# First tile's values moved behind the second tile's first heads, its first groups in halves, function table loaded at once

## The chip, the cores and the metric

One Trainium2 chip, eight cores. Every core runs the same program on its own sequence of 2048 tokens of width 1024 with the same weights, and no core exchanges anything with another. The metric is the device time in microseconds of the slowest core; lower is better.

## What is computed

```python
def attn(src):                        # 8 heads of 128, blocks of 64 tokens
    q = (src @ Wq + bq).reshape(B, nb, 64, 8, 128)
    k = (src @ Wk + bk).reshape(B, nb, 64, 8, 128)
    v = (src @ Wv + bv).reshape(B, nb, 64, 8, 128)
    scores = einsum('bnqhd,bnkhd->bhnqk', q, k) * 128 ** (-0.5)
    out = einsum('bhnqk,bnkhd->bnqhd', softmax(scores), v)
    return out.reshape(B, S, D) @ Wo + bo

def ffn(x):
    y = square(relu(x @ W_fc.T)) @ W_proj.T
    ...                               # 5 steps of a spiking neuron driven by y
    return spikes / 5

x = x + attn(layernorm(x))
x = x + ffn(layernorm(x))
```

The input is (8, 2048, 1024) float32, one batch element per core. W_fc is (4096, 1024), W_proj (1024, 4096), the four attention weights (1024, 1024).

## The kernel before

The 2048 tokens of a core are four tiles of 512 tokens (index p or t), and each of those is four row blocks of 128 tokens (index i runs over all 16, and on to 32 for the second normalization). Everything that TensorE multiplies is bfloat16; activations stand transposed, with the model dimension on the partitions.

Five programs are written out by hand, one for each engine, and tied by semaphores. The order of each is the order of its Python loops. The main work of TensorE is a list of *groups*, each eight 128x512 matmuls that fill one of three PSUM banks `ps_m`: `("q", p, h)` and `("k", p, h)` for head h of tile p, `("v", p, tt, half)` for the values of 128 tokens and half of the columns, `("o", ...)` for the output projection, `("up", ...)` for the first feed-forward product. ScalarE empties the q, k and up groups (L433, L437, L440), VectorE the v and o groups (L559, L573).

`block_keys(b)` (L65) lists the groups of *block* b, for b from -1 to 3, and s is the place of a group in this list. Block -1 is tile 0's 16 q and k groups (q and k of head 0, then of head 1, and so on), then its 8 v groups. Block b from 0 to 2 is the same 24 groups of tile b+1, and between them runs, at fixed s, the attention of tile b: `scores` at even s below 16, the transposing of the probabilities `turn_p` at odd s from 3 to 17, `values` at odd s from 5 to 19. Block 3 is 21 up groups with the attention of tile 3. After each block from 0 on come the 8 o groups of tile b. Then the feed-forward part runs alone.

Normalization of row block i goes around three engines. VectorE takes the statistics (`ln_stats`, L516, L517, L519), ScalarE makes the reciprocal root by Ln and Exp (`ln_rstd`, L415 and L418), VectorE scales into `xn` (`ln_scale`, L526), TensorE transposes it in eight 128x128 pieces into the one PSUM tile `ps_t` (`turn_x`, L241), ScalarE copies that into `xnt` (`turn_copy`, L423). The second tile's row blocks 4 to 7 are done within block -1: `ln_unit` puts statistics, root, scaling and transposing of the first at s = 2, 3, 4 and 6, and each of the next ones 4 places later. Within one place s ScalarE first does `turn_copy`, then empties the group of this s, and then `ln_rstd`. The first q group of a tile waits until all four row blocks of the tile have been copied.

At the start row blocks 0 to 3 are normalized in the order statistics 0, statistics 1, scaling 0, statistics 2, scaling 1, statistics 3, scaling 2, scaling 3.

Loads: SyncE's queue brings x, the first four row blocks into `xr` and the next ones into two buffers `xl` (L733). The load of row block i from 6 on waits until the scaling of i-2 is done (L730). Row blocks 4 and 5 wait at L746 until the first piece of Wk has landed. After row block 7 comes `bo`, a broadcast. GpSimd's queue brings the weights in order, casting float32 to bfloat16: Wq and Wk alternately in eight pieces each (one per head, read 512 KB, written 256 KB), then Wv in two halves (read 2 MB each), then, when the first v group is done, Wo, and later Wfc and Wproj. L689 holds the first of them until row block 1 has landed.

Of the kernel before, what the change touches and what calls it, by code (L numbers as in the profile page):

```python
# [49 lines left out]

def qkv_keys(p):

    keys = []
    for h in range(8):
        keys += [("q", p, h), ("k", p, h)]
    return keys + [("v", p, tt, half) for half in range(2) for tt in range(4)]

EARLY_UP = 21


def block_keys(b):  # L65

    return qkv_keys(b + 1) if b < 3 else [("up", 0, fc) for fc in range(EARLY_UP)]


def main_order():  # L70
# [8 lines left out]
    return {k: n for n, k in enumerate(keys)}  # L79


def ln_unit(b, s, first):


    if b <= 2 and s >= first and (s - first) % 4 == 0 and (s - first) // 4 < 4:
        return 4 * (b + 2) + (s - first) // 4
    return None


LN_STATS, LN_RSTD, LN_SCALE, LN_TURN = 2, 3, 4, 6  # L90


def turn_order():

    keys = [("x", i) for i in range(4)]
    for b in range(-1, 4):
        for s in range(len(block_keys(b))):
            if (i := ln_unit(b, s, LN_TURN)) is not None:
                keys.append(("x", i))
            if b >= 0 and s % 2 == 1 and 3 <= s <= 17:  # L100
                keys.append(("pt", b, (s - 3) // 2))
    keys += [("x", i) for i in range(20, 32)]
    return {k: n for n, k in enumerate(keys)}


def build_nc():
# [20 lines left out]
    def at(name, offset, cols, dtype):  # L127
        return nc.alloc_sbuf_tensor_at(name, [128, cols], dtype, offset=base + offset)
# [37 lines left out]
    nmax = at("nmax", SMALL + 736, 4, F32)  # L166
    ssum = at("ssum", SMALL + 768, 4, F32)
    rsum = at("rsum", SMALL + 800, 4, F32)


    ps_m = [e(nc.psum_tensor(f"ps_m{i}", [128, 512], F32)) for i in range(3)]
# [58 lines left out]
    def tensor_program(E):  # L230
# [18 lines left out]
        def q_or_k(key):  # L249
            kind, p, h = key  # L250
            w_sb, loaded = (wq_sb, ld_wq) if kind == "q" else (wk_sb, ld_wk)
            if h == 0 and kind == "q":
                E.wait_ge(free_t, turn_no[("x", 4 * p + 3)] + 1)
            if p == 0:
                E.wait_ge(loaded[h], 16)
            main_free(key)
            for c in range(8):
                k0 = h * 1024 + c * 128
                m = E.matmul(bank(key)[:], w_sb[:, k0:k0 + 128],  # L259
                             xnt[p % 2][:, c * 512:(c + 1) * 512],  # L260
                             start=(c == 0), stop=(c == 7))
            m.then_inc(filled(key)[0], 1)

        def v_group(key):
            _, p, tt, half = key
# [102 lines left out]
                            h_sb[fc][:, tt * 128:(tt + 1) * 128],  # L368
                            w2_sb[fc // 4][:, k0:k0 + 512], start=(fc == 0), stop=(fc == 31))

        for i in range(4):
            turn_x(i)
        for b in range(-1, 4):
            for s, key in enumerate(block_keys(b)):
                if (i := ln_unit(b, s, LN_TURN)) is not None:
# [3 lines left out]
                if b >= 0 and s % 2 == 1 and 3 <= s <= 17:  # L379
                    turn_p(b, (s - 3) // 2)  # L380
                if b >= 0 and s % 2 == 1 and 5 <= s <= 19:
                    values(b, (s - 5) // 2)
                main(key)
            if b >= 0:
                for tt in range(4):
                    for half in range(2):
                        main(("o", b, tt, half))
# [22 lines left out]
    def scalar_program(E):  # L410
        def ln_rstd(i):
            E.wait_ge(ve_var, i + 1)
            if i == 0:
                E.wait_ge(ve_eps, 1)
            E.activation(lnv[i % 2][:], mv[i % 2][:, 1:2], ACT.Ln,  # L415
                         bias=eps_sb[:, 0:1]).then_inc(ac_ln, 1)
            E.wait_ge(ac_ln, i + 1)
            E.activation(rstd[i % 2][:], lnv[i % 2][:], ACT.Exp, scale=-0.5).then_inc(ac_rstd, 1)  # L418

        def turn_copy(i):  # L420
            E.wait_ge(full_t, turn_no[("x", i)] + 1)
            dst = ln_target(i)[:].rearrange("p (c t) -> p c t", c=8)
            E.copy(dst[:, :, (i % 4) * 128:(i % 4 + 1) * 128],  # L423
                   ps_t[:].rearrange("p (c t) -> p c t", c=8)).then_inc(free_t, 1)

        def main(key):
            E.wait_ge(*filled(key))
            if key[0] == "q":
                h = key[2]
                if key == ("q", 0, 0):  # L430
                    E.wait_ge(ve_bqs, 1)
                    E.wait_ge(ld_bias, 16)
                m = E.activation(q_sb[:, h * 512:(h + 1) * 512], bank(key)[:], ACT.Identity,  # L433
                                 bias=bqs_sb[:, h:h + 1], scale=DKS)
            elif key[0] == "k":
                h = key[2]
                m = E.activation(k_sb[:, h * 512:(h + 1) * 512], bank(key)[:], ACT.Identity,  # L437
                                 bias=bias_sb[:, 8 + h:9 + h])
            else:
                m = E.activation(h_sb[key[2]][:], bank(key)[:], ACT.Relu)  # L440
            m.then_inc(emptied(key)[0], 1)

        def exps(p, h):
            n = 8 * p + h
            E.wait_ge(free_s, n + 1)
            E.activation(e_sb[n % 2][:], e_sb[n % 2][:], ACT.Exp).then_inc(ac_exp, 1)

        def store_x2(p, tt):
            for half in range(2):
                E.wait_ge(*emptied(("o", p, tt, half)))  # L450
# [12 lines left out]
        ln_rstd(1)  # L463
        turn_copy(0)
        ln_rstd(2)
        turn_copy(1)
        ln_rstd(3)
        turn_copy(2)
        turn_copy(3)
        for b in range(-1, 4):  # L470
            for s, key in enumerate(block_keys(b)):
                if (i := ln_unit(b, s, LN_TURN)) is not None:
                    turn_copy(i)
                if b >= 0 and s % 2 == 1 and 5 <= s <= 19:
                    value_copy(b, (s - 5) // 2)
                if key[0] != "v":
                    main(key)
                if b >= 0 and s % 2 == 0 and s < 16:
                    exps(b, s // 2)
                if (i := ln_unit(b, s, LN_RSTD)) is not None:  # L480
                    ln_rstd(i)
            if b >= 0:
                for tt in range(4):
                    store_x2(b, tt)
        for fc in range(EARLY_UP, 32):
            main(("up", 0, fc))
        for t in range(4):
            if t > 0:
                for fc in range(32):
                    main(("up", t, fc))  # L490
            if t < 3:
                i = 20 + 4 * t
                ln_rstd(i)
                ln_rstd(i + 1)
                turn_copy(i)
                ln_rstd(i + 2)
                turn_copy(i + 1)
                ln_rstd(i + 3)
                turn_copy(i + 2)
                turn_copy(i + 3)  # L500


    def vector_program(E):
# [108 lines left out]
        ln_scale(3)  # L612
        for b in range(-1, 4):
            keys = block_keys(b)
            added = {}
            for s, key in enumerate(keys):
                if b >= 0 and s % 2 == 0 and s < 16:
                    softmax_shift(b, s // 2)
                if b >= 0 and s % 2 == 1 and 3 <= s <= 17:
                    p_copy(b, (s - 3) // 2)  # L620
# [48 lines left out]
    def gpsimd_program(E):  # L669
# [53 lines left out]
    def sync_program(E):  # L723
# [129 lines left out]
```

## Time and profile before

| | us |
|---|---|
| median of 3 runs | 741.18 |
| lowest, highest | 739.16, 878.29 |
| profiled execution, device time | 740.5 |
| its slowest core (7), first to last instruction | 739.0 |
| its fastest core (6) | 730.7 |

The rows further down are from that profiled execution. "Page core" is core 7, the slowest. Its page shows TensorE busy for 709.6 us (96%), VectorE 368.7, ScalarE 195.9, GpSimd 26.6. In a row of a timeline the first number is the start in us from the core's first instruction, the second the length, then engine, line, operation, output and inputs, shapes and count; brackets hold the engine's idle time before it and what ended it.

### The profile page before, as it was taken

The numbers are of one execution on the slowest core, as the hardware profiler recorded it, in microseconds if no ns is written. First come the engines' busy times: TensorE is split into PE (matmuls) and PEld (weight loads), VectorE is DVE, ScalarE is ACT, GpSimd is POOL, SyncE is SP. The second block draws the span as 40 slices with busy tenths as digits, with TensorE's granted clock in tenths as the row PEclk, the third lists the DMA queues.
The fourth block names the chain that finished last, engine by engine and source line by source line (L and its number), as shares of the span: only waits on it lengthen the run. The fifth ranks groups of instructions, "written<-read, shape, count | busy, mean of one in ns | idle before, by whom it ended". The sixth has DMA issues, their size and how long they took to land.

```text
span 739.0 us, 10891 instructions; the slowest of 8 cores (730.7 to 739.0 us)
## 1 busy us (share of the span) xinstructions
PE 709.6 (96%) x3904; PEld 330.7 (45%) x3904; DVE 368.7 (50%) x632; ACT 195.9 (27%) x353; POOL 26.6 (4%) x53
## 2 busy tenths in 40 slices
PE   1979999999999999999999999999999999999996
PEld 1433454444445444444444444444444444444442
DVE  4222766565576556633656224556223656321357
ACT  3340561263056024312201332111332110332000
POOL 5000000000001000000000000000000000000000
PEclk9998999999999999999999999999999999999998
DMA  7999144257218999479321101221101121100001
GB/s 162 197 199 201 39 116 103 97 136 208 106 40 235 175 205 246 108 201 226 99 74 59 56 1 57 81 92 57 58 1 43 51 81 57 58 0 2 28 29 57
DMA packets 18771, 74.63 MB, mean 101 GB/s; under 512 B 2208, under 2 KB 2208, under 8 KB 16288
## 3 DMA queue, kind: packets, MB, share of 16 engines
q0 software_dynamic: 6768, 31.46, 22.3%
q1 hardware_dynamic: 9504, 34.08, 14.1%
q10 hardware_dynamic: 2448, 8.40, 2.9%
q8 instruction: 33, 0.54, 0.3%
q14 instruction: 18, 0.15, 0.1%
HBM read 82.33 MB, written 16.78 MB: 134 GB/s over the span
## 4 chain that ended last, share of the span: by engine, by line
PE 91%; DMA 6%; POOL 1%; DVE 1%; issue 0%; SPq 0%; DVEq 0%; POOLq 0%
PE ps_m L298 30%; PE ps_y L367 30%; PE ps_m L259 12%; PE ps_m L271 8%; PE ps_m L285 7%; DMA wv_sb<-Wv 5%; PE ps_t L241 2%; PE ps_y L320 1%; PE ps_y L348 1%; DMA xr<-x 1%; POOL wq_sb L671 1%; POOL wk_sb L671 1%; PE ps_t L332 0%; DVE acc_sb L588 0%; DVE acc_sb L585 0%
## 5 line engine op out<-in xcount | busy, mean ns | idle before, releaser
L298 PE MATMUL ps_m<-xn2t,w_sb 128*128 128x512 bf16 x1024 | 224.6, 379 | 0.0
L367 PE MATMUL ps_y<-w_sb,h_sb 128*128 128x512 bf16 x1024 | 223.6, 379 | 0.0
L367 PEld LDWEIGHTS ps_y<-w_sb,h_sb 128*128 128x128 bf16 x1024 | 99.7, 98 | 118.0
L298 PEld LDWEIGHTS ps_m<-xn2t,w_sb 128*128 128x128 bf16 x1024 | 98.9, 98 | 117.5
L440 ACT ACTIVATE h_sb<-ps_m 128x512 bf16<-128x512 f32 x128 | 76.5, 598 | 240.7 <-PE ps_m L298 240.7
L578 DVE TENSOR_TENSOR h_sb<-h_sb 128x512 bf16<-128x512 bf16 x128 | 53.4, 424 | 122.2 <-ACT h_sb L440 122.2
L588 DVE SCALAR_TENSOR_TENSOR acc_sb<-ps_y,acc_sb 128x1024 bf16<-128x1024 f32 (+1 forms) x68 | 79.0, 1162 | 7.1
L271 PE MATMUL ps_m<-wv_sb,xnt 128*128 128x512 bf16 x256 | 59.8, 390 | 5.7 <-DMA wv_sb<-Wv 5.7
L259 PE MATMUL ps_m<-xnt,wq_sb 128*128 128x512 bf16 x256 | 62.4, 388 | 1.4 <-ACT xnt L423 1.4
L259 PE MATMUL ps_m<-xnt,wk_sb 128*128 128x512 bf16 x256 | 60.8, 380 | 0.0
L585 DVE TENSOR_SCALAR acc_sb<-ps_y 128x1024 bf16<-128x1024 f32 (+1 forms) x17 | 19.8, 1163 | 82.0 <-PE ps_y L367 81.9
L285 PE MATMUL ps_m<-wo_sb,attn_sb 128*128 128x512 bf16 x256 | 55.9, 379 | 0.0
L433 ACT ACTIVATE q_sb<-ps_m,bqs_sb 128x512 bf16<-128x512 f32 x32 | 22.1, 689 | 88.5 <-PE ps_m L259 88.5
L271 PEld LDWEIGHTS ps_m<-wv_sb,xnt 128*128 128x128 bf16 x256 | 24.8, 100 | 35.8 <-issue 9.2
L285 PEld LDWEIGHTS ps_m<-wo_sb,attn_sb 128*128 128x128 bf16 x256 | 25.1, 98 | 30.2
L423 ACT COPY xn2t<-ps_t 128x1024 bf16<-128x1024 bf16 x16 | 16.2, 1012 | 79.4 <-PE ps_t L241 79.4
L573 DVE TENSOR_TENSOR xr<-ps_m,xr 128x512 f32<-128x512 f32 x32 | 22.1, 691 | 29.5 <-PE ps_m L285 29.5
L559 DVE CAST v_sb<-ps_m 128x512 bf16<-128x512 f32 x32 | 22.0, 689 | 28.1 <-PE ps_m L271 28.1
L241 PE MATMUL ps_t<-ident,xn 128*128 128x128 bf16 x256 | 21.1, 230 | 15.0 <-DVE xn L526 11.3
L259 PEld LDWEIGHTS ps_m<-xnt,wk_sb 128*128 128x128 bf16 x256 | 23.5, 98 | 26.6 <-issue 0.8
L259 PEld LDWEIGHTS ps_m<-xnt,wq_sb 128*128 128x128 bf16 x256 | 23.2, 99 | 27.1 <-issue 3.3
L516 DVE BATCH_NORM_STATS2 stat<-xl 128x6 f32<-128x512 f32 x28 | 19.2, 685 | 28.7 <-DMA xl<-x 28.7
(43 smaller groups left out, 347.9 us busy)
## 6 DMA issues: line engine op xcount, KB each, us to landing
xr<-x SPq DMA_DIRECT2D x32, 512.0 KB, 6.4
xl<-x SPq DMA_DIRECT2D x28, 512.0 KB, 4.8
w_sb<-Wfc POOLq DMA_DIRECT2D x8, 1024.0 KB, 11.8
x<-xr ACTq DMA_DIRECT2D x16, 512.0 KB, 3.2
w_sb<-Wpr POOLq DMA_DIRECT2D x8, 1024.0 KB, 29.6
out<-xr POOLq DMA_DIRECT2D x12, 512.0 KB, 2.9
wq_sb<-Wq POOLq DMA_DIRECT2D x8, 256.0 KB, 17.4
wk_sb<-Wk POOLq DMA_DIRECT2D x8, 256.0 KB, 19.0
```

Source lines behind the costliest of these rows:

```text
L241: m = E.transpose(ps_t[:, c * 128:(c + 1) * 128], xn[i % 2][:, c * 128:(c + 1) * 128], ident[:])
L259: m = E.matmul(bank(key)[:], w_sb[:, k0:k0 + 128], xnt[p % 2][:, c * 512:(c + 1) * 512], start=(c == 0), stop=(c == 7))
L271: m = E.matmul(bank(key)[:], xnt[p % 2][:, c * 512 + tt * 128:c * 512 + (tt + 1) * 128], wv_sb[:, k0:k0 + 512], start=(c == 0), stop=(c == 7))
L285: m = E.matmul(bank(key)[:], attn_sb[:, h * 512 + tt * 128:h * 512 + (tt + 1) * 128], wo_sb[:, k0:k0 + 512], start=(h == 0), stop=(h == 7))
L298: m = E.matmul(bank(key)[:], w1_sb[fc // 4][:, k0:k0 + 128], xn2t[t % 2][:, c * 512:(c + 1) * 512], start=(c == 0), stop=(c == 7))
L367: return E.matmul(ps_y[tt % 2][:, half * 512:(half + 1) * 512], h_sb[fc][:, tt * 128:(tt + 1) * 128], w2_sb[fc // 4][:, k0:k0 + 512], star ...
L433: m = E.activation(q_sb[:, h * 512:(h + 1) * 512], bank(key)[:], ACT.Identity, bias=bqs_sb[:, h:h + 1], scale=DKS)
L440: m = E.activation(h_sb[key[2]][:], bank(key)[:], ACT.Relu)
L559: E.tensor_copy(v_sb[:, v0:v0 + 512], bank(key)[:]).then_inc(emptied(key)[0], 1)
L573: E.tensor_tensor(xr[tt][:, hs], bank(key)[:], xr[tt][:, hs], ALU.add).then_inc(emptied(key)[0], 1)
L578: E.tensor_tensor(h_sb[fc][:], h_sb[fc][:], h_sb[fc][:], ALU.mult).then_inc(ve_sq, 1)
L588: m = E.scalar_tensor_tensor(acc, y, level, acc, ALU.is_gt, ALU.add)
```

## The change

- Block -1 has only the 16 q and k groups. Tile 0's 8 v groups move into block 0, after the q and k groups of tile 1's heads 0 to 3, and before those of heads 4 to 7; block 0 has 32 groups.
- In block 0 `turn_p` runs at s = 11, 13, ... 25 and `values` two places later; `scores` stays.
- Row blocks 4 to 7 in block -1: statistics at s = 3, 6, 9, 12, root one place, scaling two and transposing three places later (so 6, 9, 12, 15; before 6, 10, 14, 18, with root at 3, 7, 11, 15). Row blocks 8 to 11 in block 0: statistics at s = 14, 18, 22, 26, transposing at 18, 22, 26, 30. Blocks 1 and 2 as before.
- At the start, the first three groups (q head 0, k head 0, q head 1) are done in two halves of 256 tokens: first halves as soon as row blocks 0 and 1 are in place, between the transposes of row blocks 2 and 3, second halves after row block 3's copy.
- The order of VectorE at the start: statistics 0, scaling 0, statistics 1, scaling 1, statistics 2, statistics 3, scaling 2, scaling 3.
- ScalarE does an Ln on a constant first, before it waits for the first statistics.
- The weight loads wait for row block 0 and not for row block 1. Row block 5's load waits for Wk's second piece.

```diff
 def block_keys(b):
-    return qkv_keys(b + 1) if b < 3 else [("up", 0, fc) for fc in range(EARLY_UP)]
+    if b == -1:
+        return qk_keys(0)
+    if b == 0:
+        return qk_keys(1, range(4)) + v_keys(0) + qk_keys(1, range(4, 8)) + v_keys(1)
+    if b < 3:
+        return qk_keys(b + 1) + v_keys(b + 1)
+    return [("up", 0, fc) for fc in range(EARLY_UP)]
+
+def turn_p_head(b, s):
+    h = (s - (11 if b == 0 else 3)) // 2
+    return h if b >= 0 and s % 2 == 1 and 0 <= h < 8 else None
+
+HALVED = 3
...
-LN_STATS, LN_RSTD, LN_SCALE, LN_TURN = 2, 3, 4, 6
+LN_STATS, LN_RSTD, LN_SCALE = 0, 1, 2
+
+def ln_unit(b, s, step):
+    first, apart = {-1: (3, 3), 0: (14, 4)}.get(b, (2, 4))
+    n, rest = divmod(s - first - step, apart)
+    return 4 * (b + 2) + n if b <= 2 and rest == 0 and 0 <= n < 4 else None
+
+def ln_turn(b, s):
+    return ln_unit(b, s, 3 if b == -1 else 4)
...
+        def q_or_k_half(key, half):
+            kind, _, h = key
+            w_sb, loaded = (wq_sb, ld_wq) if kind == "q" else (wk_sb, ld_wk)
+            if half == 0:
+                E.wait_ge(loaded[h], 16)
+            if key == ("q", 0, 0):
+                E.wait_ge(free_t, turn_no[("x", 2 * half + 1)] + 1)
+            for c in range(8):
+                k0 = h * 1024 + c * 128
+                t0 = c * 512 + half * 256
+                m = E.matmul(bank(key)[:, half * 256:(half + 1) * 256], w_sb[:, k0:k0 + 128],
+                             xnt[0][:, t0:t0 + 256], start=(c == 0), stop=(c == 7))
+            return m
...
-        for i in range(4):
-            turn_x(i)
+        turn_x(0)
+        turn_x(1)
+        for s, key in enumerate(block_keys(-1)[:HALVED]):
+            q_or_k_half(key, 0)
+            if s < 2:
+                turn_x(2 + s)
...
-                main(key)
+                if b == -1 and s < HALVED:
+                    q_or_k_half(key, 1).then_inc(filled(key)[0], 1)
+                else:
+                    main(key)
...
+        E.wait_ge(ve_eps, 1)
+        E.activation(table_sb[:], eps_sb[:], ACT.Ln)
         ln_rstd(0)
+        turn_copy(0)
         ln_rstd(1)
-        turn_copy(0)
+        turn_copy(1)
         ln_rstd(2)
-        turn_copy(1)
         ln_rstd(3)
         turn_copy(2)
         turn_copy(3)
...
         ln_stats(0)
+        ln_scale(0)
         ln_stats(1)
-        ln_scale(0)
+        ln_scale(1)
         ln_stats(2)
-        ln_scale(1)
         ln_stats(3)
         ln_scale(2)
+        ln_scale(3)
...
-        E.wait_ge(ld_xr[1], 16)
+        E.wait_ge(ld_xr[0], 16)
...
         E.wait_ge(ld_wk[0], 16)
-        for i in range(4, 8):
+        xl_load(4)
+        E.wait_ge(ld_wk[1], 16)
+        for i in range(5, 8):
             xl_load(i)
```

## Rows read from the trace of the kernel before

**Rows 1.** All cores: span in us and mean granted TensorE clock.

```profile
core 1: 733.9 us, clock 0.997
core 3: 738.4 us, clock 0.996
core 7: 739.0 us, clock 0.992
```

**Rows 2.** Timeline of the page core, start to the fourth group.

```profile
6.23 0.69 DVE L516 BATCH_NORM_STATS2 stat<-xr 128x6 f32<-128x512 f32 x1 [5.04 <-DMA xr<-x]
...
7.96 1.28 ACT L415 ACT_TABLE_LOAD   x1 [7.96 <-DVE mv L519]
...
9.23 0.73 POOL L671 DMA_DIRECT2D wq_sb<-Wq  x1 [7.19 <-DMA xr<-x]
...
11.29 1.01 PE L241 MATMUL ps_t<-ident,xn 128*128 128x128 bf16 x8 [11.29 <-DVE xn L526]
...
18.07 1.01 PE L241 MATMUL ps_t<-ident,xn 128*128 128x128 bf16 x8 [1.25 <-ACT xnt L423]
...
20.43 3.57 PE L259 MATMUL ps_m<-xnt,wq_sb 128*128 128x512 bf16 x8 [1.35 <-ACT xnt L423]
...
27.39 1.89 PE L259 MATMUL ps_m<-xnt,wk_sb 128*128 128x512 bf16 x8
```

**Rows 3.** Timeline of core 0: row block 7's statistics, scaling and transposing.

```profile
50.42 0.69 DVE L516 BATCH_NORM_STATS2 stat<-xl 128x6 f32<-128x512 f32 x1 [5.31 <-DMA xl<-x]
...
52.88 0.81 DVE L526 TENSOR_SCALAR xn<-xl,mv,rstd 128x1024 bf16<-128x1024 f32 x1 [0.86 <-ACT rstd L418]
...
53.94 0.61 PE L241 MATMUL ps_t<-ident,xn 128*128 128x128 bf16 x8 [0.28 <-DVE xn L526]
```

**Rows 4.** Timeline of the page core: groups s = 4 to 6 and row block 4.

```profile
29.12 1.89 PE L259 MATMUL ps_m<-xnt,wq_sb 128*128 128x512 bf16 x8
...
29.38 0.69 ACT L437 ACTIVATE k_sb<-ps_m,bias_sb 128x512 bf16<-128x512 f32 x1 [1.04 <-PE ps_m L259]
...
30.72 0.81 DVE L526 TENSOR_SCALAR xn<-xl,mv,rstd 128x1024 bf16<-128x1024 f32 x1 [1.32 <-ACT rstd L418]
...
32.57 0.61 PE L241 MATMUL ps_t<-ident,xn 128*128 128x128 bf16 x8
...
33.02 1.89 PE L259 MATMUL ps_m<-xnt,wq_sb 128*128 128x512 bf16 x8
```

**Rows 5.** Tile view of xl, page core: the loads of row blocks 6 and 7.

```profile
L733 SPq DMA_DIRECT2D xl<-x x2: 328/328/328, 31.6 to 39.0; - x2
...
DMA to landing us min/median/max: 9.0/11.0/13.1
```

**Rows 6.** DMA view, page core, 26 to 29 us: queue, packets, MB, share of 16 engines.

```profile
q1 hardware_dynamic: 145, 0.53, 48.2%
```

**Rows 7.** DMA view, page core, 47 to 50 us, when Wv's halves load.

```profile
q0 software_dynamic: 52, 0.41, 81.2%
q1 hardware_dynamic: 52, 0.18, 22.1%
```

**Rows 8.** Tile view of wk_sb, page core: last of 16 Wq and Wk loads.

```profile
L671 POOL DMA_DIRECT2D wk_sb<-Wk x1: 557/557/557, 17.9 to 17.9; - x1
...
DMA to landing us min/median/max: 30.5/30.5/30.5
```

**Rows 9.** Timeline of the page core: first v group, first scores of block 0.

```profile
57.06 5.85 PE L271 MATMUL ps_m<-wv_sb,xnt 128*128 128x512 bf16 x16 [5.72 <-DMA wv_sb<-Wv]
...
73.64 0.33 PE L320 MATMUL ps_y<-k_sb,q_sb 128*64 128x64 bf16 x8
```

**Rows 10.** Timeline of core 1: first statistics, first scores of block 0.

```profile
7.21 0.69 DVE L516 BATCH_NORM_STATS2 stat<-xr 128x6 f32<-128x512 f32 x1 [6.01 <-DMA xr<-x]
...
68.45 0.33 PE L320 MATMUL ps_y<-k_sb,q_sb 128*64 128x64 bf16 x8
```

**Rows 11.** Timeline of core 3: first two v groups.

```profile
57.23 5.16 PE L271 MATMUL ps_m<-wv_sb,xnt 128*128 128x512 bf16 x16 [4.49 <-DMA wv_sb<-Wv]
```

More of the change, by code:

```diff
@@ L48, in spike_levels, with qk_keys, v_keys, values_head @@
     return levels
[L53 to L58, printed above, removed]
+def qk_keys(p, heads=range(8)):
+    return [(kind, p, h) for h in heads for kind in "qk"]
+def v_keys(p):
+    return [("v", p, tt, half) for half in range(2) for tt in range(4)]
 EARLY_UP = 21
 def block_keys(b):
-    return qkv_keys(b + 1) if b < 3 else [("up", 0, fc) for fc in range(EARLY_UP)]
+    if b == -1:
[8 more added lines that the diff above has]
+    return h if b >= 0 and s % 2 == 1 and 0 <= h < 8 else None
+def values_head(b, s):
+    return turn_p_head(b, s - 2)
+HALVED = 3
 def main_order():
@@ L79, in main_order @@
     return {k: n for n, k in enumerate(keys)}
[L82 to L87, printed above, removed]
-LN_STATS, LN_RSTD, LN_SCALE, LN_TURN = 2, 3, 4, 6
+LN_STATS, LN_RSTD, LN_SCALE = 0, 1, 2
[5 more added lines that the diff above has]
+    return ln_unit(b, s, 3 if b == -1 else 4)
 def turn_order():
@@ L97, in turn_order @@
         for s in range(len(block_keys(b))):
-            if (i := ln_unit(b, s, LN_TURN)) is not None:
+            if (i := ln_turn(b, s)) is not None:
                 keys.append(("x", i))
-            if b >= 0 and s % 2 == 1 and 3 <= s <= 17:
-                keys.append(("pt", b, (s - 3) // 2))
+            if (h := turn_p_head(b, s)) is not None:
+                keys.append(("pt", b, h))
     keys += [("x", i) for i in range(20, 32)]
@@ L168, in build_nc @@
     rsum = at("rsum", SMALL + 800, 4, F32)
+    table_sb = at("table_sb", SMALL + 832, 1, F32)
     ps_m = [e(nc.psum_tensor(f"ps_m{i}", [128, 512], F32)) for i in range(3)]
@@ L369, in down_step @@
                             w2_sb[fc // 4][:, k0:k0 + 512], start=(fc == 0), stop=(fc == 31))
-        for i in range(4):
-            turn_x(i)
+        turn_x(0)
[4 more added lines that the diff above has]
+                turn_x(2 + s)
         for b in range(-1, 4):
             for s, key in enumerate(block_keys(b)):
-                if (i := ln_unit(b, s, LN_TURN)) is not None:
+                if (i := ln_turn(b, s)) is not None:
                     turn_x(i)
@@ L378, in tensor_program @@
                     scores(b, s // 2)
[L379 to L382, printed above, removed]
-                main(key)
+                if (h := turn_p_head(b, s)) is not None:
+                    turn_p(b, h)
+                if (h := values_head(b, s)) is not None:
+                    values(b, h)
+                if b == -1 and s < HALVED:
+                    q_or_k_half(key, 1).then_inc(filled(key)[0], 1)
+                else:
+                    main(key)
             if b >= 0:
@@ L412, in ln_rstd @@
             E.wait_ge(ve_var, i + 1)
-            if i == 0:
-                E.wait_ge(ve_eps, 1)
             E.activation(lnv[i % 2][:], mv[i % 2][:, 1:2], ACT.Ln,
@@ L471, in scalar_program @@
             for s, key in enumerate(block_keys(b)):
-                if (i := ln_unit(b, s, LN_TURN)) is not None:
+                if (i := ln_turn(b, s)) is not None:
                     turn_copy(i)
-                if b >= 0 and s % 2 == 1 and 5 <= s <= 19:
-                    value_copy(b, (s - 5) // 2)
+                if (h := values_head(b, s)) is not None:
+                    value_copy(b, h)
                 if key[0] != "v":
@@ L603, in vector_program @@
         ln_stats(0)
+        ln_scale(0)
         ln_stats(1)
-        ln_scale(0)
+        ln_scale(1)
         ln_stats(2)
-        ln_scale(1)
         ln_stats(3)
         ln_scale(2)
+        ln_scale(3)
         E.wait_ge(ld_bias, 16)
         E.tensor_single_scalar(bqs_sb[:], bias_sb[:, 0:8], DKS, ALU.mult).then_inc(ve_bqs, 1)
-        ln_scale(3)
         for b in range(-1, 4):
@@ L618, in vector_program @@
                     softmax_shift(b, s // 2)
-                if b >= 0 and s % 2 == 1 and 3 <= s <= 17:
-                    p_copy(b, (s - 3) // 2)
+                if (h := turn_p_head(b, s)) is not None:
+                    p_copy(b, h)
                 if b >= 0 and s % 2 == 1 and s < 16:
```

## Prediction, made before the changed kernel was run

> **What bounds the kernel now.** I read the page first: TensorE is busy for 96% of the span, so only what stands between its groups can be won. The list of waits, restricted to TensorE, then shows that all of its waits on the page core lie before 58 us: the first transposes (11.29 us), the gaps while row blocks 0 to 3 go round (row 18.07 shows one of 1.25), and one of 5.72 us for Wv [rows 2, 9]. After block 0's first scores nothing waits. I therefore ask for one number per core: when block 0 begins. The rest of the span, 739.0 − 73.64 = 665.4 us on the page core and 733.9 − 68.45 = 665.45 on core 1 [rows 1, 9, 10], is the same on both, and the change leaves its work as it is. The 8 v groups that now come before block 0 move behind its start; a group takes 29.12 − 27.39 = 1.73 us [rows 2, 4], so they are 13.8 us. A core gains what block 0's start moves ahead of 59.8 us (page core, 73.64 − 13.8) or of 54.65 (core 1, 68.45 − 13.8). The metric is the slowest core. Cores 7 and 3 are slowest today, because they waited 5.72 and 4.49 us for Wv and then ran part of 16 matmuls at the lower clock: 5.85 and 5.16 us, where two groups at the full clock take about 3.6 (2 × 1.73 and the last one's tail) [rows 1, 4, 9, 11]. Core 1 had hardly such a wait. So a change that cures that wait helps the slow cores, and what it costs shows on core 1.
>
> **Start.** Before: statistics at 6.23, first transposes 11.29 [rows 2]. In between lie the table load, 1.28 us, which the new dummy Ln takes while ScalarE has nothing else to do (its cover is the wait for x), and row block 1's statistics, which stood ahead of scaling 0. Without both, statistics to transposes takes what it took on core 0: 53.94 − 50.42 = 3.52 us [rows 3]. New: 6.23 + 3.5 = 9.75. Row block 1 follows when scaling 0 has gone: statistics to scaling 2.46, scaling about 0.8 [rows 3], so transposes at 9.75 + 3.25 = 13.0. From transposes to the first group it was 20.43 − 18.07 = 2.36 us [rows 2]; the first half group starts at 15.4. At the lower clock (1.2 GHz; the first group took 3.57 us for 8 matmuls where 8 later take 1.73) a half takes 1.7, the transposes 0.95 and the next half 1.7: transposes 3 at 19.7. The third half runs under their copy, which is done 2.1 us after the transposes begin (2.36 less what the higher clock saves), at 21.8. Three second halves of 0.86 us: the fourth group starts at 24.4, before at 27.39. **3.0 us earlier**, 18.2 us after the first statistics. Splitting costs nothing more: 24 extra matmuls and weight loads ride under matmuls of 256 columns (0.108 us), since even 8 of 128 columns with their loads cost only 33.02 − 32.57 = 0.45 us [rows 4]. The first Wq piece was issued at 9.23 on row block 1's landing; now it is issued some 2.4 us earlier, as the first row block lands at 6.2, and should be there by 15.4. Core 1's first statistics come at 7.21 [rows 10]: fourth group at 25.4.
>
> The Trainium skill (ScalarE: Activation LUTs, section What ACT_TABLE_LOAD costs) counts a drain of 1.38 us beside the load of 1.28. By it the dummy Ln saves 2.7 us instead of the 1.3 I see; the rows of before hold no such drain, as Ln follows the load at once, and my chain, taken from a normalization without a load, needs neither.
>
> **Row blocks 4 to 7 in block -1.** Here the change adds a wait. ScalarE makes the root right after emptying the group one place after the statistics. In the row, that group (s = 3) ends at 29.12, ScalarE empties it at 29.38, scaling starts at 30.72 and takes 0.81 [rows 4], and the transposes can follow 0.25 us later (53.94 − 52.88 − 0.81) [rows 3]: 2.66 us after the group's end. Before, two groups (3.45 us) lay between, and TensorE never noticed. Now one does, 1.73 us. TensorE waits 0.93 us at each of s = 6, 9, 12 and 15, and behind it wait all later groups: 3.7 us, which eats the 3.0 of the start. Three groups, a turn and a wait make 3 × 1.73 + 0.45 + 0.93 = 6.57 us. Counted from the fourth group's start S: transposes 4 at S + 3.45 + 2.66 = S + 6.1, 5 at S + 12.7, 7 at S + 25.8, block 0 at S + 25.8 + 0.45 + 1.73 = S + 28.0, if x is there.
>
> **Row block 7.** Its load is issued when scaling 5 is done, at S + 12.55. Before, this load (issued 39.0) took 13.1 us, that of row block 6 (issued 31.6) 9.0 [rows 5]. The reason is in the queues: beside Wq and Wk pieces SyncE's queue moved 145 packets in 3 us; beside Wv's, whose packets are 8 KB (0.41 MB in 52), it moved 52, packet for packet with the other queue [rows 6, 7]. A row block is 128 packets. In the new kernel the load is issued 2.0 us earlier (36.95 for 39.0), and Wv comes earlier too, as the weights start 2.4 us earlier, though they must share with x then, so by perhaps 1.5. The load meets Wv almost as before. Bounds: 9.0 and 13.1 us; I take 11.5, nearer to 13.1. From landing to transposes are 3.55 us [rows 3], so transposes 7 are at S + 12.55 + 11.5 + 3.55 = S + 27.6, 1.8 us late; any load over 9.7 us is late. TensorE then stands 2.7 us. A wait of 4.49 us was followed by 1.5 us lost at the lower clock [rows 11]; this one may cost anything from nothing to that, and being well shorter I take 0.3. Block 0 starts at S + 27.6 + 2.2 + 0.3 = **S + 30.1**.
>
> [...]
>
> **What is moved at no cost.** The v groups' wait for Wv goes: it ended at 57.06 [rows 9], and the groups now start 8 groups and 4 scores after 54.5, near 69; 12 us of cover. Wq and Wk: the last piece lands at 17.9 + 30.5 = 48.4 even unmoved [rows 8]; its group would start at S + 28 = 52.5. GpSimd's load of Wo waits for the first v group and so comes some 10 us later than before; between it and the first o group lie 23 groups, 40 us, more than the 30.5 of the slowest load [rows 8]. In block 0 row blocks 8 to 11 keep two groups between root and transposes. `turn_p` and `values` come 8 places later, with the same spacing.
>
> **Sum.** Page core: S = 24.4, block 0 at 54.5, 5.3 us ahead of 59.8: 733.7. Core 1: S = 25.4, block 0 at 55.5, 0.85 us behind 54.65: 734.75, the slowest. Around the span lie 740.5 − 739.0 = 1.5 us. **Forecast 736.3 us**, 4.2 below the profiled execution, which itself is 0.7 below the median of 741.18. Core 3 should do as core 7.
>
> **Rivals.**
> - *Row block 7 in time.* If it loads in 9.7 us or less, as row block 6 did, only the four waits of 0.93 remain: core 1 starts block 0 at 53.4, 1.25 ahead: 732.65 + 1.5 = **734.2**. For it: each us that the load gains on Wv counts nearly threefold, by the packet rates. Against: row block 7 took 13.1 us and is moved by little. Chance 0.25.
> - *Nothing waits.* Should the chain root, scaling, transposes fit in one group, 3.7 us more are won: core 1 at 49.7, **730.5**. Against it stand the durations of rows 4. Chance 0.05.
> - *Slower.* Row block 7's load falls wholly among Wv's packets and takes 15 us. Transposes 7 are 5.3 us late, TensorE stands 6.2 us and then loses about 2.3 us at the lower clock (2.2 within 16 matmuls after 5.72 [rows 9]): block 0 on core 1 at 25.4 + 12.55 + 15 + 3.55 + 2.2 + 2.3 = 61.0, **741.8**. It ends above 740.5 from a load of about 14.2 us on. Chance 0.14.
> - *The start gains less.* The weights now compete with row blocks 2 and 3; if these or the first Wk piece come 2 us late, all moves by 2: **738.3**. Chance 0.1.
>
> **Numbers.** Forecast case 0.46. The range 732.5 to 740.5 leaves out the second rival and nearly all of the slower one, together below 0.2. A difference of 2%, about what a measurement of this kernel can tell from no change, is 15 us, and there are hardly 12 us of waits and lower clock before block 0 that could be won on any core: faster by over 2% 0.01, slower by over 2% 0.02, within 2% 0.97.
>
> **What the changed profile would show.** Fourth group near 24.4 us on a core whose first statistics are at 6.2. Four gaps of about 0.9 us ahead of the transposes at s = 6, 9, 12, 15, released by the scaling, the last one near 2.7. The load of row block 7 at 11.5 us. No wait for Wv. Spans of the eight cores close together, 732 to 735, with the even cores of before no faster or slower by up to 2 us. I am wrong if TensorE waits in block 0 or for a Wq or Wk piece, if the gaps at s = 6 to 12 are absent, or if a core's remainder after block 0's start, plus 13.8 us, is not 679.2.

## The result, and the profile after

The changed kernel takes 740.7 us (median of 21 runs), the kernel before 738.6 in the runs beside it. The ratio is 1.0037, with a 95% interval of 1.0028 to 1.0046: slower by 0.3 to 0.5%, some 2.7 us. The forecast was 736.3, in a range up to 740.5. The sign was wrong. The prediction also took 2% for about the smallest difference that a measurement of this kernel can tell from none; the interval here is 0.1% either way.

The profiled execution of the changed kernel has core 0 as its slowest, with a span of 739.1 us. Here are four of its cores (span and mean granted TensorE clock), then the stretch of core 0, the page core, that the argument turned on:

```profile
core 0: 739.1 us, clock 0.993
core 1: 736.0 us, clock 0.993
...
core 5: 734.9 us, clock 0.995
...
core 7: 738.8 us, clock 0.994
```

```profile
7.26 0.69 DVE L570 BATCH_NORM_STATS2 stat<-xr 128x6 f32<-128x512 f32 x1 [6.08 <-DMA xr<-x]
...
10.38 0.69 DVE L570 BATCH_NORM_STATS2 stat<-xr 128x6 f32<-128x512 f32 x1
...
11.83 1.01 ACT L474 COPY xnt<-ps_t 128x1024 bf16<-128x1024 bf16 x1 [2.28 <-PE ps_t L272]
12.74 0.30 ACT L466 ACTIVATE lnv<-mv,eps_sb 128x1 f32<-128x1 f32 x1
...
25.94 1.89 PE L290 MATMUL ps_m<-xnt,wk_sb 128*128 128x512 bf16 x8
...
32.05 0.61 PE L272 MATMUL ps_t<-ident,xn 128*128 128x128 bf16 x8 [0.77 <-DVE xn L580]
...
38.62 0.61 PE L272 MATMUL ps_t<-ident,xn 128*128 128x128 bf16 x8 [0.77 <-DVE xn L580]
...
45.17 0.61 PE L272 MATMUL ps_t<-ident,xn 128*128 128x128 bf16 x8 [0.77 <-DVE xn L580]
...
55.65 1.01 PE L272 MATMUL ps_t<-ident,xn 128*128 128x128 bf16 x8 [4.68 <-DVE xn L580]
56.45 3.62 PE L290 MATMUL ps_m<-xnt,wk_sb 128*128 128x512 bf16 x8
60.00 0.37 PE L366 MATMUL ps_y<-k_sb,q_sb 128*64 128x64 bf16 x8
```

Read it from below. Block 0's first scores are at 60.00; the rest of the span is 739.1 − 60.0 = 679.1 us. The prediction had 679.2 for that remainder (665.4 and the 13.8 of the moved groups), so nothing was won or lost behind that point on this core, and its whole result lies before it. The three waits of 0.77 us ahead of the transposes at s = 6, 9 and 12 are there, and at s = 15 a wait of 4.68 (3.7 to 5.2 on the eight cores). The group behind this wait takes 3.62 us where its neighbours take 1.89: from 55.65 to 60.00 the granted clock is 0.50, which is the lower level of 1.2 GHz. The chain of work that ended last (start, length) names what was late, and the tile view of `xl` gives the load of row block 7 as issued at 38.4:

```profile
38.44 13.60 DMA xl<-x
```

```profile
L787 SPq DMA_DIRECT2D xl<-x x1: 327/327/327, 38.4 to 38.4; - x1
...
DMA to landing us min/median/max: 13.6/13.6/13.6
```

The DMA view from 44 to 47 us (queue, packets, MB, share of 16 engines; q0 is GpSimd's queue, q1 SyncE's) is as in [rows 7]:

```profile
q0 software_dynamic: 53, 0.43, 86.2%
q1 hardware_dynamic: 47, 0.19, 18.1%
```

Row block 7's load took 13.6 us, among Wv's 8 KB packets. The first line of the DMA view from the load's issue to its landing lets one count them: packets in all, less those under 8 KB.

```profile
DMA packets 668, 2.71 MB, mean 199 GB/s; under 512 B 84, under 2 KB 84, under 8 KB 484
```

Of these 184 two belong to the queue that fetches instructions, so 182 packets of Wv started while this load was under way. TensorE has no wait on any core for Wq, Wk or Wv any more.

### The profile page after: what moved, and what is told of

Same layout as the page of the kernel before. It is cut to its first block, busy times and chain, and to the rows that moved or that the text cites. A ratio compares the mean times of both kernels' runs of the same rounds, so it can differ in the third digit from the quotient of the medians.

```text
span 739.1 us, 10942 instructions; the slowest of 8 cores (734.9 to 739.1 us)
## 1 busy us (share of the span) xinstructions
PE 710.1 (96%) x3928; PEld 333.5 (45%) x3928; DVE 367.4 (50%) x632; ACT 196.6 (27%) x354; POOL 26.8 (4%) x53
## 3 DMA queue, kind: packets, MB, share of 16 engines
q1 hardware_dynamic: 9504, 34.08, 14.2%
## 4 chain that ended last, share of the span: by engine, by line
PE 94%; DMA 3%; DVE 2%; issue 1%; ACT 1%; DVEq 0%; ACTq 0%; SPq 0%
PE ps_m L344 30%; PE ps_y L413 30%; PE ps_m L290 13%; PE ps_m L317 8%; PE ps_m L331 7%; PE ps_t L272 2%; DMA xl<-x 2%; PE ps_y L366 1%; PE ps_m L306 1%; PE ps_y L394 1%; DMA xr<-x 1%; DVE xn L580 1%; PE ps_t L378 0%; DVE acc_sb L642 0%; ACT lnv L466 0%
## 5 line engine op out<-in xcount | busy, mean ns | idle before, releaser
L290 PE MATMUL ps_m<-xnt,wq_sb 128*128 128x512 bf16 x240 | 56.9, 380 | 0.0
L580 DVE TENSOR_SCALAR xn<-xl,mv,rstd 128x1024 bf16<-128x1024 f32 x28 | 22.6, 811 | 24.5 <-ACT rstd L469 23.8
L290 PEld LDWEIGHTS ps_m<-xnt,wq_sb 128*128 128x128 bf16 x240 | 21.7, 98 | 23.5
```

The lines of the kernel that those rows point to most:

```text
L290: m = E.matmul(bank(key)[:], w_sb[:, k0:k0 + 128], xnt[p % 2][:, c * 512:(c + 1) * 512], start=(c == 0), stop=(c == 7))
L580: E.tensor_scalar(xn[i % 2][:], src[:], mv[i % 2][:, 0:1], rstd[i % 2][:, 0:1], ALU.subtract, ALU.mult).then_inc(ve_xn, 1)
```

## Experiments

The theory after the result: the move of the v groups made block 0 wait for row block 7, which loads too slowly because it meets Wv; behind that wait the clock is low. The rivals: the loss is in the moved groups, in the short waits of 0.77 us, in bo, or simply in full DMA engines. Ratios are to the kernel before, run beside each (its medians 737.2 to 738.6 us); where two variants were run beside different ones, the difference of their ratios is the fairer comparison than that of their medians.

**Issue the load earlier.** Row blocks 6 and 7 get buffers of their own.

```diff
+    xe = [at(f"xe_{i}", W1A + 4096 * i, 1024, F32) for i in range(2)]
...
+            if i in (6, 7):
+                E.dma_start(out=xe[i % 2][:], in_=rows(x_h, i)).then_inc(ld_xe[i % 2], 16)
+                return
```

> The changed kernel with row blocks 6 and 7 in two buffers of their own (in the space of the first Wfc piece, empty until then), so that both loads are issued right behind row block 5's and not when scalings 4 and 5 are done. Theory (row block 7's load comes late among Wv's packets; TensorE stands 4.0 to 4.7 us and then runs a turn and a group at the lower clock): the long gap ahead of the transposes at s = 15 shrinks to the 0.77 us of the other three, the lost clock goes too, block 0's first scores come 28.0 us after the fourth group's start instead of 34.1, and the time falls from 740.7 to about 735, 0.5% below the kernel before. Rival A (the loss is in the moved groups or in block 0): the gap shrinks, but the time stays near 740. Rival B (the DMA engines are simply full, an earlier issue does not land earlier, or makes Wq and Wk late): a wait of 3 us or more appears elsewhere before block 0 and the time stays within 1 us of 740.7.

Measured 734.9 us, ratio 0.9952 (0.9935 to 0.9969). On its page core, core 6:

```profile
51.39 0.61 PE L276 MATMUL ps_t<-ident,xn 128*128 128x128 bf16 x8 [0.77 <-DVE xn L584]
51.84 1.89 PE L294 MATMUL ps_m<-xnt,wk_sb 128*128 128x512 bf16 x8
53.66 0.33 PE L370 MATMUL ps_y<-k_sb,q_sb 128*64 128x64 bf16 x8
```

The long wait is 0.77 us, the group 1.89, and 5.8 us are back (6.3 by the ratios). Rival A falls. Rival B shows in small: on this core TensorE waited once for a Wq piece, 0.9 us, and on four others 0.5 to 1.6 for a Wq or Wk piece, as 2.5 MB of x and bo were now issued early and Wk's last piece landed at 47.0 us on the mean of eight cores, 43.8 in the whole change. The load itself was no shorter: with two others of its queue ahead of it, it took 14.1 to 16.1 us, without a single packet of Wv, and landed at 34.5 us on the mean, 16 us earlier than in the whole change.

**Make Wv's packets small.**

```diff
-            w_load(wv_sb[:, half * 4096:(half + 1) * 4096], wv_h[half], ld_wv[half])
+            for c in range(4):
+                w_load(wv_sb[:, half * 4096 + c * 1024:half * 4096 + (c + 1) * 1024],
+                       wv_h[half][:, c * 1024:(c + 1) * 1024], ld_wv[half])
```

> The changed kernel with Wv loaded in eight pieces of 1024 columns (4 KB read and 2 KB written per partition) in place of two of 4096. Nothing else moves. Theory (the queues are served packet for packet, and Wv's large packets starve SyncE's queue): row block 7 lands in 9 to 10 us and not 13 to 13.6, packets of SyncE's queue beside Wv rise from about 52 to over 100 in 3 us, and the time falls to about 735. Rival (the load is slow because of the broadcast of bo behind it or because the engines are full): still 12 to 14 us and a time within 1 us of 740.7.

Measured 734.8 us, ratio 0.9947 (0.9929 to 0.9965). Row block 7 on the page core, core 5, and the queues from 44 to 47 us, while it loads:

```profile
L789 SPq DMA_DIRECT2D xl<-x x1: 328/328/328, 37.8 to 37.8; - x1
...
DMA to landing us min/median/max: 9.3/9.3/9.3
```

```profile
q1 hardware_dynamic: 136, 0.49, 60.0%
q0 software_dynamic: 138, 0.25, 54.1%
```

The load is issued at 37.8, nearly where it was, and lands in 9.3 us and not 13.6 (8.7 to 9.8 on the eight cores, 12.6 to 14.1 before the edit). Only the form of another load changed. GpSimd's packets are 1.8 KB on the mean instead of 8, and SyncE's queue moves 136 packets in 3 us, as expected, where it moved 47. The engines as a whole moved nearly the same, 199 GB/s during the one load and 213 during the other; what changed is the division: 1.93 MB of the weights went by during the load on core 0 of the whole change, 1.04 MB here. So the slowness is Wv's packets and not a lack of bandwidth alone.

**Take bo out of the way.** It is issued after row blocks 8 and 9.

```diff
-        E.dma_start(out=bo_sb[:], in_=bass.AP(bo_h.tensor, 0, [[0, 128], [1, 1024]])).then_inc(ld_bo, 16)
         xl_load(8)
         xl_load(9)
+        E.dma_start(out=bo_sb[:], in_=bass.AP(bo_h.tensor, 0, [[0, 128], [1, 1024]])).then_inc(ld_bo, 16)
```

> The changed kernel with the broadcast of bo issued after row blocks 8 and 9 and not right after row block 7. If bo, which is read 128 times from one place, slows row block 7's load, this lands in about 9 us and the time falls by 4 to 6 us. Theory (Wv's packets are the reason, bo only stands behind in the same queue): row block 7 still takes 12.5 to 13.6 us and the time stays within 0.7 us of 740.7.

Measured 740.2 us, ratio 1.0026 (1.0012 to 1.0040); row block 7 took 13.7 us on the page core, 13.4 on the mean. bo stands behind it in the same queue; taking it away did nothing for the load, and the time cannot be told from that of the whole change.

**Keep the clock.**

```diff
+                    if i == 7:
+                        for c in range(18):
+                            E.matmul(ps_y[1][:, 0:512], wq_sb[:, 0:128], xnt[0][:, 0:512],
+                                     start=True, stop=True)
                     turn_x(i)
```

> The changed kernel with 18 extra 128x512 matmuls (3.9 us, on data that is there, into a PSUM tile not yet in use) just ahead of the transposes at s = 15. Row block 7 is as late as before, so only the clock changes. Theory (of the 6 us lost there, about 2 are the lower clock after the wait): the transposes take 0.6 us and the group 1.9, not 1.0 and 3.6, block 0 starts about 2 us earlier, time about 738.6. Rival (the wait alone costs, the clock would fall anyway or the extra work delays the transposes): within 0.5 us of 740.7 or above.

Measured 738.4 us, ratio 0.9998 (0.9983 to 1.0014), 2.3 us below the whole change by the medians, 2.9 by the ratios. Page core, core 6:

```profile
50.11 4.05 PE L428 MATMUL ps_y<-xnt,wq_sb 128*128 128x512 bf16 x18
56.58 0.61 PE L272 MATMUL ps_t<-ident,xn 128*128 128x128 bf16 x8 [2.42 <-DVE xn L584]
57.02 1.89 PE L290 MATMUL ps_m<-xnt,wk_sb 128*128 128x512 bf16 x8
```

The row block is as late as before (its load took 12.3 to 15.2 us on the eight cores, 15.2 on this one), but transposes and group run at the full clock: 0.61 and 1.89 us, and 2.3 from the transposes to block 0 on every core. So the 6 us are two terms: some 4 of waiting, some 2 of clock behind it. Useless matmuls won the second.

**The short waits.** Statistics, root and scaling of row blocks 4 to 7 one place earlier, transposes where they are.

```diff
-    first, apart = {-1: (3, 3), 0: (14, 4)}.get(b, (2, 4))
+    first, apart = {-1: (2, 3), 0: (14, 4)}.get(b, (2, 4))
...
-    return ln_unit(b, s, 3 if b == -1 else 4)
+    return ln_unit(b, s, 4)
```

> The changed kernel with statistics of row blocks 4 to 7 one place earlier (s = 2, 5, 8, 11, root and scaling too, transposes where they are), so that two groups lie between root and transposes. Theory: the three waits of 0.77 us at s = 6, 9, 12 vanish. The load of row block 7 is issued 2.7 us earlier but still meets Wv and takes 12 to 13.5 us, so TensorE waits at s = 15 as long as before and the clock still falls: time 737.5 to 739, 2 to 3 us below the whole change. Rival (these waits cost nothing of their own, since row block 7 decides anyway): within 0.7 us of 740.7.

Measured 732.8 us, ratio 0.9947 (0.9928 to 0.9965). That is 8 us below the whole change by the medians and 6.6 by the ratios, as the kernel before ran 1.4 us faster in this series; theory had 2 to 3 and the rival none. Both were wrong. The reason is a second effect of the same edit. Page core, core 1:

```profile
L787 SPq DMA_DIRECT2D xl<-x x1: 327/327/327, 34.8 to 34.8; - x1
...
DMA to landing us min/median/max: 8.7/8.7/8.7
```

```profile
48.04 1.89 PE L290 MATMUL ps_m<-xnt,wq_sb 128*128 128x512 bf16 x8 [2.35 <-DMA wq_sb<-Wq]
```

Scaling 5 is done earlier, so row block 7's load is issued 9.8 us after the fourth group (24.97) and not 12.5, gets through before Wv (two of its packets) and takes 8.7 us. Three waits of 0.77, the long wait and the clock go together on seven cores (0.4 and 0.6 us are left on two of them); on core 3 the load met 35 of Wv's packets, took 10.8 us and cost 1.7 us of waiting. What is late next are the last Wq and Wk pieces, up to 2.4 us.

**The halves of the change.** The part at the start alone (v groups in block -1, row blocks 4 to 7 at their old places):

```diff
-    if b == -1:
-        return qk_keys(0)
-    if b == 0:
-        return qk_keys(1, range(4)) + v_keys(0) + qk_keys(1, range(4, 8)) + v_keys(1)
...
-    h = (s - (11 if b == 0 else 3)) // 2
+    h = (s - 3) // 2
...
-    first, apart = {-1: (3, 3), 0: (14, 4)}.get(b, (2, 4))
+    first, apart = 2, 4
```

> The part at the start alone: half groups, VectorE's and ScalarE's new order, the early Ln, the weights released by row block 0, row block 5's load behind Wk's second piece. The 8 v groups stay in block -1 and row blocks 4 to 7 keep their places (transposes at s = 6, 10, 14, 18). Theory: the fourth group starts 18.2 to 18.7 us after the first statistics (before 21.2), TensorE has no waits of 0.77, but it reaches the v groups 2.5 to 3 us earlier while Wv lands only 1 to 2 us earlier, so most of this gain is waited away: the Wv wait grows on every core, to 3 to 7 us, with the lower clock behind it. Time 735.5 to 738.5, against 738.3 before and 740.7 for the whole change. Rival (the start is worth its 2.5 to 3 us whole): 735.5 or less with a Wv wait no longer than before.

Measured 740.0 us, ratio 1.0038 (1.0024 to 1.0052): slower, outside my span. Page core, core 6:

```profile
48.22 1.89 PE L286 MATMUL ps_m<-xnt,wk_sb 128*128 128x512 bf16 x8 [1.53 <-DMA wk_sb<-Wk]
57.45 5.40 PE L313 MATMUL ps_m<-wv_sb,xnt 128*128 128x512 bf16 x16 [7.34 <-DMA wv_sb<-Wv]
```

TensorE waited for Wv on all eight cores, 5.5 to 7.3 us; before, only cores 3 and 7 waited long. The first half of Wv landed at 52.6 to 57.2 us (mean 54.7), before at 48.9 to 57.0 (mean 52.0), although its loads were issued 2.9 us earlier on the mean. The x loads come earlier there too (row block 7 at 36.0 on this core, 39.0 in [rows 5]) and take their share ahead of Wv; that this is why Wv lands later was not tested by itself.

The move alone, with the start as before (whole groups, old order, weights on row block 1, table when needed; only row block 5's load stays behind Wk's second piece):

```diff
-HALVED = 3
+HALVED = 0
...
-        E.wait_ge(ld_xr[0], 16)
+        E.wait_ge(ld_xr[1], 16)
```

> The move alone: v groups into block 0 and row blocks 4 to 7 three places apart, with the start as before (whole groups, weights released by row block 1, table loaded when needed). Theory (the late row block 7 and the four waits belong to the move, 34 us from the fourth group to block 0, 679.2 us after it): the fourth group comes at 27.4 to 29 us on the slow cores, block 0 at 61.5 to 63, and the time is 742 to 744.5, 2 to 3.5 us above the whole change. Rival (the early weights of the new start bring Wv forward and make row block 7 late): with the old start it lands in 9 to 11 us and the time is 738 or less.

Measured 743.5 us, ratio 1.0086 (1.0070 to 1.0102), as expected. Core 1, slowest beside core 4:

```profile
57.04 1.01 PE L272 MATMUL ps_t<-ident,xn 128*128 128x128 bf16 x8 [3.83 <-DVE xn L575]
61.40 0.44 PE L366 MATMUL ps_y<-k_sb,q_sb 128*64 128x64 bf16 x8
```

Row block 7's load took 12.5 to 13.6 us on the eight cores, so the late row block comes with the move and is there without the early weights. On cores 3, 5 and 6 already row block 6 was late, by 2.0 to 3.5 us. Each half alone makes the kernel slower, by 2.8 and 6.3 us; together it is 2.7. Read together with the waits above: the start brings TensorE forward, and the move takes away the wait for Wv in which that gain would end.

**Weights released by row block 1 again**, in the whole change.

```diff
-        E.wait_ge(ld_xr[0], 16)
+        E.wait_ge(ld_xr[1], 16)
```

> The changed kernel with one thing undone: the weight loads wait again for row block 1, not for row block 0, so they are issued about 2.5 us later. Theory (the DMA engines are full from 10 us on, so an earlier issue did not bring Wk's last piece in earlier; what decides is how many of row block 7's packets meet Wv): Wk's last piece lands within 1 us of where it did (43.8 us on the mean over cores), TensorE has no new wait on wq_sb or wk_sb, the first row blocks land no later, and the time is 739 to 741. Rival (the early release brings the weights 2 us forward, as the prediction had it): they land 2 us later now, Wv too, and row block 7, meeting Wv later, lands in 11 us or less, so that the time falls to 736 to 738.

Measured 739.6 us, ratio 1.0019 (0.9998 to 1.0040): by time no difference from the whole change can be claimed. The trace decides more. Wk's last piece landed at 47.1 us on the mean of eight cores, 43.8 in the whole change, so my expectation of 1 us was wrong and the early release does bring the weights 3 us forward. Row block 7 loaded in 11.7 us on the mean, where the whole change has 13.2, but it was mixed: 8.0 to 14.1. The rival is half right. Core 1, then core 4:

```profile
L787 SPq DMA_DIRECT2D xl<-x x1: 328/328/328, 36.8 to 36.8; - x1
...
DMA to landing us min/median/max: 8.0/8.0/8.0
```

```profile
L787 SPq DMA_DIRECT2D xl<-x x1: 328/328/328, 35.6 to 35.6; - x1
...
DMA to landing us min/median/max: 14.1/14.1/14.1
```

Core 1 ended at 731.5 us, the best of the eight, core 4 at 737.4. The same load, issued within 1.2 us, takes 8 or 14 us. From 41 to 44 us the queues of core 1, then those of core 4, show why:

```profile
q0 software_dynamic: 133, 0.24, 52.8%
q1 hardware_dynamic: 129, 0.48, 48.8%
```

```profile
q0 software_dynamic: 92, 0.34, 67.3%
q1 hardware_dynamic: 86, 0.31, 29.5%
```

On core 1 the other queue still holds pieces of Wq and Wk (1.8 KB a packet), and SyncE's queue moves 0.48 MB; on core 4 Wv's packets stand among them (3.7 KB on the mean), and it moves 0.31. When Wk's last piece lands is no measure of this: 13.0 us after the load's issue on core 1, 12.0 on core 4. The number of Wv's packets is one. From issue to landing, core 1 and then core 4:

```profile
DMA packets 751, 1.80 MB, mean 224 GB/s; under 512 B 85, under 2 KB 85, under 8 KB 749
```

```profile
DMA packets 873, 2.76 MB, mean 196 GB/s; under 512 B 100, under 2 KB 100, under 8 KB 761
```

Without the instruction queue's, two each, that is none on core 1 and 110 on core 4. The packet records give the same for every core; the means of eight cores in the runs that load Wv in two halves and issue row block 7 from `xl`:

| run | first Wv packet after the load's issue, us | Wv packets met | load, us |
|---|---|---|---|
| p2_move_only | 0.3 | 198 | 13.0 |
| before | 1.6 | 180 | 13.1 |
| whole change | 2.6 | 153 | 13.2 |
| p1_start_only | 4.1 | 93 | 12.2 |
| u1_weights_after_row1 | 5.1 | 79 | 11.7 |
| e11_two_bo (below) | 6.9 | 33 | 9.2 |
| t1_two_groups | 8.4 | 7 | 9.0 |

Single cores follow the same line: 8.0 to 9.5 us with up to 17 of these packets, 9.7 to 11.2 with 35 to 63, 11.1 to 14.1 with 75 to 115, and 12.3 to 15.2 from 133 to 224, with no further rise.

**Combinations.** The first has three edits: small Wv loads, two groups between root and transposes, and at the start statistics 1 ahead of scaling 0 (ScalarE's root 1 ahead of copy 0).

> The changed kernel with three edits: Wv in eight pieces, two groups between root and transposes as in the run before this one, and at the start statistics of row block 1 ahead of scaling 0 again (with the table already loaded). Theory: row block 7 lands in 9 us, no wait is longer than 0.5 us between the fourth group and block 0, which comes about 25 us after the fourth group (34.1 in the whole change), and the fourth group 17.9 us after the first statistics (18.7): time 731 to 732.5, 0.9% below the kernel before. Rival (with TensorE 3 us faster through this stretch the Wq and Wk pieces become late in their turn): waits of 0.5 us or more on wq_sb or wk_sb and a time of 733 to 735.

Measured 732.1 us, ratio 0.9931 (0.9917 to 0.9946). The rival came in part: waits of 0.4 to 2.0 us each for the last Wq and Wk pieces on five of eight cores, yet the time is in the first span. The start did not do what was expected: the fourth group came 17.9 to 18.9 us after the first statistics, 18.3 on the mean of eight cores, where 17.9 was expected and the whole change has 18.0 to 18.7 and 18.5. bo, 512 KB, runs ahead of these pieces, so it was moved behind row blocks 8 and 9, first without and then with small Wv loads, both with two groups between root and transposes:

> The changed kernel with two groups between root and transposes (as in the run t1_two_groups, 732.8 us) and the broadcast of bo issued after row blocks 8 and 9. Theory (in t1_two_groups the next thing late are the last Wq and Wk pieces, by 1.2 to 2.4 us, because x and bo were moved ahead of them): without bo's 512 KB ahead of them these waits shrink by 1 us or more, and the time falls to 731 to 732. Rival (the x loads alone make them late): waits and time as in t1_two_groups, within 0.5 us of 732.8.

Measured 732.9 us, ratio 0.9927 (0.9909 to 0.9945). The waits for Wq and Wk were gone on every core, but on its slowest, core 1, TensorE waited some 3 us for scalings again, and row block 7 took 11.7 us there (35.7 to 47.4): it met Wv once more (95 packets). By its time this run is the rival's (within 0.5 us of 732.8); by its trace the first half of the theory held and won nothing that the time shows.

> As e11_two_bo, with Wv in eight pieces too. Theory: with row block 7 in time by its earlier issue, Wv's packet size decides nothing any more; time as e11_two_bo within 0.7 us, 731 to 732.5. If small packets still pay, 730 or less.

Measured 730.8 us, ratio 0.9901 (0.9882 to 0.9919): 7 us below the kernel before, 1.0%, the fastest kernel of this study. Small packets still paid, against my expectation of no effect: the early load alone leaves some cores on the edge. In the run before, cores 1, 3 and 5 met 44 to 95 of Wv's packets and loaded row block 7 in 9.7 to 11.7 us; here all cores need 8.0 to 8.9. Page core, core 0, where block 0 begins some 25 us after the fourth group (34.1 in the whole change):

```profile
25.96 1.67 PE L290 MATMUL ps_m<-xnt,wk_sb 128*128 128x512 bf16 x7
...
48.37 0.61 PE L272 MATMUL ps_t<-ident,xn 128*128 128x128 bf16 x8
...
50.63 0.33 PE L366 MATMUL ps_y<-k_sb,q_sb 128*64 128x64 bf16 x8
```

## Why the prediction was wrong

Its sum for a core whose first statistics come at 7.2 us was 734.75 us of span; the measured one (core 0, 7.26) is 739.1. The 4.4 us between them are three terms.

**The term that failed most: row block 7's load, 11.5 us, measured 13.6 (+2.1).** The mechanism stood in the prediction, [rows 5 to 7] carried it, and e2 and the table under u1 show it. The bounds were 9.0 and 13.1, and the row nearest to the changed case was the upper one. I took the load 1.6 us below it, on the ground that the weights would move forward by less than the load. By the landing of Wk's last piece this was even so: on the mean of eight cores it came 4.9 us after the load's issue before and 6.9 after. But what the load meets is Wv's first packets, and their distance from its issue grew by 1.0 us only, from 1.6 to 2.6, and in the table under u1 the load is as long at 0.3 as at 2.6 us and shortens only from 4.1 on. So the load stayed where it was, 13.2 us on the mean after 13.1: the step that failed is taking a value between the bounds for so small a shift, where the runs show a plateau at 13 us and a fall only behind it. The old 13.1 was the value to take. The rest of the step held: issued 12.5 us after the fourth group (12.55), transposes 3.6 us after landing (3.55). With the load at 8.7 to 9.8 us (e2) or issued 17 us earlier (e1), the wait is 0.77 or 0.86 on every core.

**The clock behind the wait, 0.3 us, measured 2.15 (+1.85).** From transposes 7 to block 0 were 60.00 − 55.65 = 4.35 us, where 2.2 are needed at the full clock. [rows 11] had shown 1.5 us lost after a wait of 4.49; after 4.68 it was somewhat more. So this term failed because the wait did: I had priced it for 2.7 us, and in the traces of all runs the waits from 1.9 to 3.7 us were followed by the lower clock on some cores and not on others (not after 2.93 us on core 1 of e11), those from 3.8 us on always; ahead of block 0 such waits, of 3.8 to 5.2 us, cost 0.9 to 2.1 us. e4 measures it alone: 2.3 us by the medians, 2.9 by the ratios.

The page of the Trainium skill (TensorE: Matmul & The Clock Gate, section HAM oscillation — how this bites in real kernels) describes the same: a wait for a DMA sends the clock to its lower level, and the work after it pays. The trace agrees: after 0.77 us no loss, after 4.68 us a group of 3.62 us in place of 1.89; on core 5 of the same trace a wait of 3.72 us cost nothing. I had the figure of [rows 11] and reckoned the term from a wait that was itself too short.

**The start, 18.2 us from statistics to fourth group, measured 18.7 (+0.5).** The step "row block 1 follows when scaling 0 has gone" left out ScalarE's queue. In the new order its copy of row block 0 (11.83) stands ahead of the root of row block 1 (12.74), whose statistics were ready at 11.97, so transposes 1 came 3.8 us after transposes 0 and not 3.25. That it is the order of this queue which costs is not shown: e9 put root 1 ahead of copy 0 (and statistics 1 ahead of scaling 0) again and won 0.1 us on the mean, as transposes 0 came later in its turn. Over the eight cores the term is 18.0 to 18.7, and the rest of it stays open. Of a moved step every engine's queue counts; I checked VectorE's only.

**What held.** The waits for root and scaling: 0.77 us each for 0.93 predicted, at the places named. Nothing late in block 0, nothing for Wq, Wk and Wv. The remainder of 679.1 us for 679.2 on core 0, and 679.3 or 679.4 on cores 1 to 3. On cores 4 to 7 it was 679.9 to 680.0, and there the granted clock stood at 0.81 for some 5 us near 250 us (core 4: 248.2 to 253.0), with TensorE busy.

**What did not hold beside these.** The spans were to be 732 to 735, with the even cores of before slower by up to 2 us; they were 734.9 to 739.1, and cores 0 and 2, at 731.5 and 730.9 before, ended at 739.1 and 738.1. Part of that is that which cores receive x first changed between the executions. The cores with early x lost too: 730.7 to 731.5 before, 734.9 to 736.3 now.

**The baseline.** The sum was made against one execution of 740.5 us, in which two cores had waited 4.5 and 5.7 us for Wv. The kernel before has since shown medians of 737.2 to 738.6. What the change cures, the slow cores' wait, is rarer than that profile made it look; at the true baseline even my own sum would have been a gain of 2 us and not of 4.

**The rivals.** "Slower", 0.14, is what happened, with the mechanism named there; its threshold, a load of 14.2 us against 740.5, is about 12 us against 738 (with 1.5 us for the clock), and that lies inside the bounds of 9.0 and 13.1 that I had myself. A chance of 0.14 for it was too small. "Row block 7 in time" is e1 and e2: 734.9 and 734.8, where 734.2 was worked out.

## What to carry to other kernels

When work is taken off the front of a wait, look at what the engine reaches next: here the v groups had been the cover under which the next tile's x arrived, and moving them exposed a load that had little to spare (in the kernel before, TensorE already waited 0.3 to 1.3 us for row block 7's scaling on four cores). A load's time is that of the queue it meets, so an unchanged load has no fixed duration: the same 512 KB took 8 to 15 us, and cutting another transfer into smaller pieces (e2) or issuing this one ahead of it (e1) was worth 6 us. And waits of 3.8 to 5.2 us on TensorE cost 0.9 to 2.1 us again in clock: count it as part of the wait.

## What the hardware showed that I had not expected

The load's time has a plateau and a cliff. Wv's first packet 0.3, 1.6 or 2.6 us behind its issue made no difference (13.0 to 13.2 us); 8.4 us behind, it took 9.0. Between single cores that is core 0 of the whole change, issued at 38.4 us and 13.6 long, and core 1 of t1, issued at 34.8 and 8.7 long: 3.6 us sooner in, 8.5 sooner out. And filling a wait with 18 useless matmuls is worth 2.3 us (740.7 to 738.4) with nothing else changed.
